# Ternary octonion weights prepared in an earlier stage and laid out through DRAM, the scan's output projection joined to the scan, and octonion tiles of 128 rows

**Profile.** How to read it: one execution, slowest core, us unless ns; L and a number is a source line. 1 busy time by engine, 2 the same in 40 slices (tenths; PEclk the granted TensorE clock), 3 DMA queues, 4 the chain that set the end, 5 groups by cost and what they waited for, 6 DMA issues and landing times. The chain is left out here.

```text
span 1822.0 us, 23934 instructions
## 1 busy us (share of the span) xinstructions
PE 1604.1 (88%) x8390; PEld 1324.7 (73%) x8390; DVE 971.4 (53%) x1718; ACT 760.2 (42%) x1525; POOL 628.8 (35%) x618
## 2 busy tenths in 40 slices
PE   6799999999999688787999999999999988656459
PEld 5578888888888566665788888888888766634348
DVE  5525555555555664547234444444444556599762
ACT  5434444444443342445333343333333334344363
POOL 4524343443433200126233434343333310276212
PEclk9999999999999988889999999999999998788869
DMA  7400101110120360546310101101102046110030
GB/s 262 156 32 18 41 20 34 40 40 12 46 81 0 113 199 1 188 169 199 102 41 12 47 7 53 40 12 52 40 12 86 12 139 208 49 45 1 14 71 12
DMA packets 75605, 123.29 MB, mean 68 GB/s; under 512 B 6805, under 2 KB 42805, under 8 KB 71690
## 3 DMA queue, kind: packets, MB, share of 16 engines
q1 hardware_dynamic: 75530, 122.31, 20.7%
HBM read 102.86 MB, written 19.43 MB: 67 GB/s over the span
## 5 line engine op out<-in xcount | busy, mean ns | idle before, releaser
L67 PE MATMUL x_c_kp<-x_w_hi,x_ct_hi 128*128 128x512 f32 x512 | 210.9, 412 | 11.9 <-POOL x_ct_lo L756 8.5
L67 PE MATMUL x_c_vp<-x_w_hi,x_ct_hi 128*128 128x512 f32 x512 | 211.7, 413 | 2.0 <-ACT x_c_vv L613 2.0
L762 POOL TENSOR_TENSOR x_c_krr<-x_c_kms,minus_half 128x4 f32<-128x4 f32 x128 | 128.9, 1007 | 230.5 <-DVE x_c_kms L671 230.5
L613 ACT ACTIVATE x_c_vv<-x_c_vp 128x512 f32<-128x512 f32 x128 | 76.5, 597 | 300.5 <-PE x_c_vp L69 300.5
L69 PE MATMUL x_c_kp<-x_w_hi,x_ct_lo 128*128 128x512 f32 x512 | 201.7, 394 | 0.0
L68 PE MATMUL x_c_kp<-x_w_lo,x_ct_hi 128*128 128x512 f32 x512 | 200.9, 392 | 0.0
L69 PE MATMUL x_c_vp<-x_w_hi,x_ct_lo 128*128 128x512 f32 x512 | 200.8, 392 | 0.0
L68 PE MATMUL x_c_vp<-x_w_lo,x_ct_hi 128*128 128x512 f32 x512 | 200.0, 391 | 0.0
L756 POOL TENSOR_TENSOR x_ct_lo<-x_ct_raw,x_ct_hi 128x512 fp32r<-128x512 f32 x62 | 79.6, 1283 | 306.7 <-ACT x_ct_hi L599 306.7
L604 ACT ACTIVATE x_c_ksq<-x_c_kp 128x512 f32<-128x512 f32 x128 | 76.6, 598 | 213.8 <-PE x_c_kp L69 213.8
L767 POOL TENSOR_TENSOR x_c_k_lo<-x_c_kT,x_c_k_hi 128x512 fp32r<-128x512 f32 x114 | 146.7, 1287 | 0.0
(11 more groups left out here) (330 smaller groups left out, 3666.7 us busy)
## 6 DMA issues: line engine op xcount, KB each, us to landing
x_ct_raw<-ctxT SPq DMA_DIRECT2D x64, 256.0 KB, 3.5
x_o_raw<-wo SPq DMA_DIRECT2D x64, 256.0 KB, 6.0
x_q_raw<-wq SPq DMA_DIRECT2D x14, 1024.0 KB, 6.0
x_q_raw<-wkv SPq DMA_DIRECT2D x8, 1024.0 KB, 5.7
q_scratch<-x_ocur SPq DMA_DIRECT2D x32, 256.0 KB, 2.4
x_c_qcur<-q_scratch SPq DMA_DIRECT2D x16, 512.0 KB, 4.2
o_scratch<-x_ocur SPq DMA_DIRECT2D x16, 512.0 KB, 3.0
x_o_oraw<-o_scratch SPq DMA_DIRECT2D x32, 256.0 KB, 3.6
```

Source lines behind the costliest of these rows:

```text
L67: pe.matmul(out, a_hi, b_hi, start=first, stop=False)
L613: act.activation(vv[:, par, t, j * COLS:(j + 1) * COLS], vp[:], ACT.Copy).then_inc(v_done, 1)
L762: pool.tensor_tensor(krr[:, j, :], kms[:, j, :], c.minus_half[:, 0:GRP], ALU.pow).then_inc(krr_done, 1)
```

**Old kernel.**

| what | value |
|---|---|
| median of 3 runs | 1823.29 us (1823.08 to 1825.19) |
| the profiled execution's own time, and its span | 1824.28 us, 1822.0 us |
| one context batch of the second cross-attention, 930 to 997 us | TensorE busy 66.75 of 67 us, granted clock 1.00, DMA share 0.05 |
| scan, 1595 to 1715 us | VectorE busy 114.57 of 120 us, TensorE 69.84, GpSimd 73.61, granted clock 0.86, DMA share 0.04 |
| end of the scan and projection stage, 1715 to 1770 us | VectorE 35.37 of 55 us, TensorE 21.99, granted clock 0.74, DMA share 0.29 |
| octonion stage, 1770 to 1822 us | TensorE 48.09 of 52 us, VectorE 15.07, granted clock 0.93, DMA share 0.03 |

**Reference program.**

```python
# selective scan (L1_attn), D = 1024 channels, N = 16 states
delta = softplus(dt @ Wdt.T + dt_bias)
state = exp(delta * A) * state + (delta * u) * Bm      # along t
y = (state * Cm).sum(n) + u * D_param
x = x + (y * silu(gate)) @ W_out.T
# octonion feed-forward (L1_ffn), hidden 8 * 170 = 1360
def ternary_dequant(W):
    scale = mean(abs(W))
    return scale * clip(round(W / scale), -1, 1)
def oct_ternary_linear(xp, W):
    M = einsum('jik,jod->koid', S_OCT, ternary_dequant(W))   # signed copies of 8 blocks
    return einsum('...id,koid->...ko', xp, M)
h = silu(oct_ternary_linear(x, w_gate)) * oct_ternary_linear(x, w_up)
x = x + oct_ternary_linear(h, w_down)
```

**Modification.** The ternary matrices are now loaded, summed and rounded in the self-attention stage; their plus and minus versions are stored to DRAM. In the first two batches of the second cross-attention 192 DMAs from DRAM to DRAM lay them out as the full signed matrices, in four bursts of 48. Three loads bring these in: gate and up during the scan, down at the start of the octonion stage. The scan's projection weights are loaded one chunk at a time in the scan, split by ScalarE and GpSimd, and multiplied at the scan's end; its buffers become rings of 4 and 3 pieces in place of two whole chunks, and the projection's result shares memory with `dA[0]`. The octonion stage makes the LayerNorm itself and works through 11 tiles of 128 rows (the last has 80).

```diff
 # Ternary (now made once for the whole kernel)
+    def sync_in(self, sp):                      # self-attention, SyncE, after its first weights
+        for i in range(3):
+            sp.dma_start(self.w[:, i], self.w_drams[i]).then_inc(self.w_in[i], 16)
+    def sync_out(self, sp):                     # after the output projection's weights
+        for i in range(3):
+            for neg, done in ((0, self.pos_done), (1, self.neg_done)):
+                sp.wait_ge(done, i + 1)
+                sp.dma_start(self.tern_dram[i, neg]..., self.tern[:, i, neg]...).then_inc(self.stored, 16)
+    def scalar_sums(self, act):
+        for i in range(3):
+            act.wait_ge(self.w_in[i], 16)
+            act.activation(..., self.w[:, i], ACT.Abs, accum_out=self.sums[:, i:i + 1]).then_inc(self.sum_done, 1)
+    def tensor(self, pe):
+        pe.wait_ge(self.sum_done, 3)
+        pe.matmul(self.total, self.ones[:], self.sums[:], start=True, stop=True).then_inc(self.total_ready, 1)
+    def spread(self, sp, part, parts):          # 3 * 64 DMAs in 4 parts
+        if part == 0:
+            sp.wait_ge(self.stored, 16 * 6)
+        for at in range(part * 3 * OC * OC // parts, (part + 1) * 3 * OC * OC // parts):
+            which, i, k = at // (OC * OC), at // OC % OC, at % OC
+            src = self.tern_dram[which, int(self.sign[i][k] < 0)]
+            if which < 2:
+                sp.dma_start(self.in_dram[which, i % 2 * OIN:(i % 2 + 1) * OIN, i // 2, k, :],
+                             src.rearrange("(c j o) -> c j o", c=OIN, j=OC)[:, i ^ k, :])...
+            else:
+                sp.dma_start(self.down_dram[i, :, k, :],
+                             src.rearrange("(j o c) -> j o c", j=OC, o=OHID)[i ^ k])...
+    def load_in(self, sp, which, m, done):
+        sp.wait_ge(self.spread_done[which], 16 * OC * OC)
+        sp.dma_start(m[:].bitcast(F32), self.in_dram[which].rearrange("p a k o -> p a (k o)"))...
 # stage_context, SyncE, pair 0
                 for t in range(2, CHUNKS):
                     load_chunk(pair, par, t)
+                    if fill:
+                        fill(sp, par * 2 + t - 2, 4)
 # stage_self_attention
         def _(act):
             first_halves_scalar(act, norm, first)
+            ternary.scalar_sums(act)
             act.wait_ge(q_ready, 1)
...
             proj.scalar(act)
+            for i in range(3):
+                ternary.scalar_negate(act, i)
...
+            ternary.vector_scales(dve)          # after kdiag
+            for i in range(3):
+                ternary.vector_round(dve, i)
             proj.split_lo(dve, 0)
...
             project(kv[:, TOK:], COLS + P).then_inc(kv_ready, 1)
+            ternary.tensor(pe)
             for g in range(SREP):
                 last = project(two[:, g * TOK:(g + 1) * TOK], g * P)
 # stage_scan
+    XR, HR = 4, 3
-        x = sb("sc_x", [P, 2, MN, TOK])
-        hc = sb("sc_hc", [P, 2, MN, TOK])
+        x = sb("sc_x", [P, XR, PN, TOK])
+        hc = sb("sc_hc", [P, HR, PN, TOK])
+        out = [dA[0][:, t * D:(t + 1) * D] for t in range(TT)]
...                                              # SyncE, after the broadcasts of B and C
+            ternary.load_in(sp, 0, m_gate, m_in)
+            ternary.load_in(sp, 1, m_up, m_in)
+            for k in range(MC):
+                if k >= 2:
+                    sp.wait_ge(w_lo_done, k - 1)
+                sp.dma_start(w_raw[:, k % 2], wout_dram[k // DC][:, k % DC, :]).then_inc(w_in[k % 2], 16)
...                                              # ScalarE, behind the decays of chunk k
+                act.wait_ge(w_in[k % 2], 16 * (k // 2 + 1))
+                act.activation(w_hi[:, k, :], w_raw[:, k % 2], ACT.Copy).then_inc(w_hi_done, 1)
...                                              # GpSimd, behind the inputs of chunk k
+                pool.wait_ge(w_hi_done, k + 1)
+                pool.tensor_tensor(w_lo[:, k, :], w_raw[:, k % 2], w_hi[:, k, :].bitcast(F32),
+                                   ALU.subtract).then_inc(w_lo_done, 1)
...                                              # TensorE, at the end; product(k) is 6 matmuls of 512 columns
+            pe.wait_ge(h_done, PIECES * MC - 1)
+            for k in range(2):
+                product(k)
+            sums(MC - 1, PIECES - 1)
+            for k in range(2, MC):
+                last = product(k)
...                                              # VectorE, at the end
+            dve.wait_ge(out_ready, 1)
+            for t in range(TT):
+                dve.tensor_tensor(c.x[:, t, :], c.x[:, t, :], out[t], ALU.add).then_inc(summed, 1)
-def stage_scan_output(c, acc, ternary, xT_hi, xT_lo):      # the stage of its own, with its calls
 # stage_octonion
-    n = 2 * OC                                   # 16 tiles of OHALF = 85 rows
+    rows = [min(P, OC * OHID - P * f) for f in range((OC * OHID + P - 1) // P)]
+    n = len(rows)                                # 11 tiles
+            ternary.load_down(sp, m_down, down_in)
...                                              # TensorE
+            norm.tensor(pe)
+            pe.wait_ge(m_in, 32)
+            pe.wait_ge(norm.done, TT)
...
+                if f == LAG:
+                    pe.wait_ge(down_in, 32)
+                if f >= LAG:
+                    pe.wait_ge(lo_done, f - LAG + 1)
+                    for t in range(TT):
+                        down(f - LAG, t)
+            pe.wait_ge(lo_done, n)
+            for t in range(TT):
+                for f in range(n - LAG, n):
+                    last = down(f, t)
+                last.then_inc(out_ready, 1)
```

More of the change, by code:

```diff
@@ L573, in run @@
             def run(pair, par):
+                fill = spread if isinstance(pair, int) and pair == 0 else None
                 if attends(pair, par):
@@ L1191, with stage_self_attention @@
 SREP = NH // NKV
-def stage_self_attention(c, w_dram, wo_dram, xT_hi, xT_lo, aT_hi, aT_lo):
+def stage_self_attention(c, ternary, w_dram, wo_dram, xT_hi, xT_lo, aT_hi, aT_lo):
     nc = c.nc
@@ L1235, in stage_self_attention @@
         first = FirstWeights(c, st, "sa", w_dram, raw, wh, wl, hi_done, lo_done)
+        ternary.open(st, ps("te_total", [P, 3])[:])
         block = st.enter_context(nc.Block())
@@ L1240, in _ @@
             first.sync(sp)
+            ternary.sync_in(sp)
             proj.sync(sp)
+            ternary.sync_out(sp)
         @block.scalar
@@ L1266, in _ @@
             norm.gpsimd(pool)
+            ternary.gpsimd(pool)
             pool.memset(diag8[:], 1.0)
@@ L1518, in _, with stage_scan @@
                 last.then_inc(pj_ready, 1)
-def stage_scan(c, wx, wdt, lnw, dt_bias, A, Dp, bc_dram, u, sg, yT_hi, yT_lo):
+def stage_scan(c, wx, wdt, lnw, dt_bias, A, Dp, bc_dram, u, sg, wout_dram, ternary, m_gate, m_up, m_in):
     nc = c.nc
@@ L1600, in _, with sums, product @@
                     last.then_inc(dl_ready, 1)
+            def sums(k, q):
+                pe.wait_ge(hc_done, PIECES * k + q + 1)
+                for n in range(PN):
+                    last = pe.matmul(yp[k % 2][:], c.ident[:], hc[:, (PIECES * k + q) % HR, n, :],
+                                     start=q == n == 0, stop=q == PIECES - 1 and n == PN - 1)
+                last.then_inc(hc_used, 1)
+            def product(k):
+                pe.wait_ge(w_lo_done, k + 1)
+                pe.wait_ge(lo_done, k + 1)
+                for t in range(TT):
+                    toks = slice(t * P, (t + 1) * P)
+                    last = split_matmul(pe, out[t], yT_hi[:, k, toks], yT_lo[:, k, toks], w_hi[:, k, :], w_lo[:, k, :],
+                                        k == 0, k == MC - 1)
+                return last
             for k in range(MC):
                 if k >= 2:
[L1604 to L1609, removed]
+                    pe.wait_ge(y2_done, k - 1)
+                for q in range(PIECES - (k == MC - 1)):
+                    sums(k, q)
+            pe.wait_ge(h_done, PIECES * MC - 1)
[5 more added lines that the diff above has]
+            last.then_inc(out_ready, 1)
         @block.scalar
@@ L1753, in _ @@
                         dve.wait_ge(c_in[q], 16)
-                    if k >= 2 and q == 0:
-                        dve.wait_ge(y_ready, k - 1)
+                    if at >= HR:
+                        dve.wait_ge(hc_used, at - HR + 1)
                     dve.wait_ge(h_done, at + 1)
-                    dve.tensor_tensor(hc[:, k % 2, piece(q)], h[:].rearrange("p (n t) -> p n t", n=PN),
+                    dve.tensor_tensor(hc[:, at % HR], h[:].rearrange("p (n t) -> p n t", n=PN),
                                       c_all[:, piece(q), :], ALU.mult).then_inc(hc_done, 1)
@@ L1784 @@
 class Ternary:
-    NAMES = ("gate", "up", "down")
-    SHAPES = ([P, OC, OHID], [P, OC, OHID], [OHALF, OC, 2, OIN])
-    FLAT = ("p a b -> p (a b)", "p a b -> p (a b)", "p a b c -> p (a b c)")
     COUNT = OC * OHID * OIN
[L1797 to L1848, removed]
@@ L1850, in gpsimd_ones, with __init__ @@
```

(234 more changed lines are left out.)

83 lines of the change are left out of this document (25 added, 58 removed).

**Forecast.** It took TensorE as waiting behind the scan and as bounding the octonion stage; 1823 - 25 - 13.5 + 4 + 10 + 2 = 1800.5 us, predicted as 1801, range 1786 to 1816, faster 0.9.

**After the run.** The edit hardly moved the run time (-0.42%).

The changed kernel takes 1815.42 us (median of 5 runs, 1812.34 to 1818.32) against 1823.38 us: a ratio of 0.9958, 95% interval 0.994 to 0.9975. It is faster, by 8 us or 0.4%. The profiled execution took 1812.34 us, its span is 1810.6 us; the one of before took 1824.28, so the spans of the two traces differ by 11.4 us where the medians differ by 8. Two large changes of opposite sign make up this small one.

A forecast was written before the change was run, and what follows sets the result against it.

The forecast's parts named there:

- The added terms: Three costs added to the time: self-attention some 4 us, the scan 10 us, the 192 small context DMAs 2 us.
- its way to the other side: Second context stage: near 1840 us if each of four 48-DMA bursts delays a context chunk 10 to 15 us; slower 0.07.
- Behind the scan: Between scan and octonion matmuls: about 36 projection matmuls left, octonion matmuls start near 1745, about 25 us saved.
- The octonion stage: Octonion matmuls on TensorE: 11 tiles in place of 16 save 15 us, the last tile's wait takes about 1.5 back.
- The scan: Scan piece 4: first projection weight arrives behind two 2.8 MB layouts, near 1618, moving the piece to about 1623; 10 us lost.
- Self-attention: Before the query projection: 2.1 MB of ternary weights and 3 sums of about 1.5 us delay it some 4 us.

**Why the prediction was wrong: both savings right, the price of 192 small DMAs not.**

The main cause of the small gain is the order in which SyncE, which starts all DMAs of this kernel, issues them. In the second context stage a burst of 48 layout DMAs keeps SyncE for 31 us, about 0.64 us for each; the loads of context chunks 3 and 4 stand behind the first two bursts, ScalarE waits 12.0 and 21.3 us for them, and the stage loses 28.7 us. With the same DMAs in bursts of 22 or less, and the 64 of the down matrix issued in the scan, the kernel took 1788.25 us instead of 1815.42. With half as many DMAs moving the same bytes it took 1786.37; with as many moving twice the bytes over twice the rows, 1816.92 (these two lay the blocks out without their right signs, so only their times count). So the loss follows the number of DMAs ahead of a chunk load, not the traffic.

The forecast was 1801 us, 22 less than before; the gain was 8. That 1815.42 still lies inside the stated 1786 to 1816 us is luck: a term 27 us too small was in part made up by two other costs that were put too high.

Point by point:

- **The added terms: the failed step.** "For the 192 small DMAs in the first context batches I count 2 us" measured 28.7 us. No row stood behind the 2 us, and the sum held no time of the engine that issues them. The trace of before has a row to price it with: the issue of a chunk load takes SyncE 333 ns, so 48 DMAs at that price are an estimated 16 us ahead of the next load. The prediction did name the mechanism, as its way to the other side, with each of four bursts holding back a chunk by 10 to 15 us ("near 1840 us" is the low end of the 1838 to 1858 that these prices give), but gave that ending little chance. Two of the four did, by 12.0 and 21.3 us. Behind the other two the loads of chunks 7 and 8 were issued at 995.68 and 1032.55 us and split at 1006.53 and 1039.93 without a wait for them: the first two waits had already pushed that need back.
- **Behind the scan, 25 us to be saved, with the projection's weights already split and the rounding gone.** Right: 26.8, though its parts came out otherwise. The octonion matmuls now start 21.1 us after the scan's last C product instead of 47.8. The 36 projection matmuls that were left began 4.05 us after that product, where nothing was counted, and took 8.55 us instead of 11 (1755.94 to 1764.49, 0.24 us each where 0.30 was taken); the sum, stage entry and LayerNorm took 8.45 us instead of 11.
- **The octonion stage, 15 us saved by 11 tiles in place of 16, less 1.5 for the last tile.** Right: 52.0 us became 37.7, 14.4 less before rounding, with 220 matmuls instead of 320. TensorE stood 1.4 us for GpSimd's low half of the last tile.
- **The scan, 10 us to be lost to projection weights that queue behind the layouts.** Right in mechanism, too large in size. The wait at piece 4 came, and was 4.35 us. The first weight's split began 15.0 us after the first scan piece, where its arrival had been put 19.6 us after it: the layouts came at about 390 to 460 GB/s in most slices and were in by about 1637 us. The scan as a whole lost 5.3 us; the rest, about 1 us, was not looked into. With the smaller bursts and the first weights loaded ahead of the layouts the wait went, and the scan took 124.9 us instead of the 129.2 that it took with the smaller bursts alone; the kernel took 1783.36 us instead of 1788.25.
- **Self-attention, 4 us to be lost while TensorE waits for three sums over the ternary weights.** Wrong: nothing was. The weights were taken as 2.1 MB and the sums as 1.5 us each; in the new flat layout all 128 rows hold different weights, 1.04 MB (3 x 87,040 values of 4 bytes), and a sum takes 0.77 us and a 0.19 us read. All three were done at 681.6 us, before the key and value projection ended at 684.5. The stage came out 1.9 us shorter; in the two profiled executions the 24 matmuls of its output projection took 5.9 us at a granted clock of 1.00, where they had taken 7.4 us at 0.77.

Put together: the prediction's own terms, with 28.7 in the place of 2, 26.8 for 25, 14.4 for 13.5, 5.3 for 10 and -1.9 for +4, give 1823 - 26.8 - 14.4 - 1.9 + 5.3 + 28.7 = 1813.9 us; 1815.42 was measured. The two errors in the small added terms, 10.6 us together, hid part of the large one.

**What to carry to other kernels.**

Count DMAs as work of the engine that issues them: number times the time of one issue, in the order of that engine's program, and set it against the slack of the next load that something waits for. Here a chunk load was needed 22 us after the load ahead of it was issued (from 895 to 917 us), so a burst of 22 DMAs, 14 us of issuing, fits between two loads, and one of 48, 31 us, does not. An idle share of the DMA engines and a bound stage beside it say nothing on this; the timeline of the issuing engine does. And when bytes are moved off a critical stretch, look at which small load stands behind them in the same queue.

**What the runs showed of the hardware that was not expected.**

- Issuing cost SyncE a median of 592 ns for a DMA of 64 rows from DRAM to DRAM and 694 ns for one of 170 rows, against 333 ns for a chunk load of 256 KB to on-chip memory. From 42.5 KB to 85 KB in a DMA the cost did not move (592 and 592 ns with the same rows, 602 ns with twice the rows).
- With an outermost dimension of 2 the same 85 KB cost 2454 ns of issuing, and the DMA engines were busy 0.16 of the time instead of 0.73: SyncE was held although most DMA engines stood idle. The whole kernel went from 1816.92 to 2135.37 us by the order of two dimensions.
- TensorE, starved in the second context stage, showed a granted clock of 0.82 over 930 to 997 us where it had 1.00 before: behind the first wait its matmuls of 512 columns started 0.43 us apart, at the lower of its two levels, and from 937 us on 0.23 us apart again.
- The Trainium skill, "Trainium Kernel Development and Optimization", section "Key Constraints", says that issuing from several engines only saves the issuing engine's time, since all DMAs run on the same 16 engines; here that time was the loss, but no run moved the layout DMAs to another engine's queue.
